# A layer's last 22 columns in three sub-blocks, with other orders at the start and at the end of a layer

## The diff under test

The last six groups of a layer become three sub-blocks of two groups (8, 8 and 6 columns), so a layer has 52 sub-blocks; the places that derived offsets and semaphore counts from a constant sub-block width now look them up. VectorE and ScalarE go through these groups in a new order. ScalarE's clears wait for the store of the node table. Four of the eight gathers of the first part of `z` are issued ahead of the fix row's scatter, four behind it. The filler products between the last groups go from 3 to 5, and the lead of the gathers in the first layer from 16 to 20 groups.

```diff
@@ -17,7 +17,8 @@
 SUP = SB * SUBS
 RING = 3
 LEAD = 8
-LEAD0 = 16
+LEAD0 = 20
+ZEARLY = 4
 HEADC = 48
 HEADM = 56
 HEAD_PACE = {16: 3, 24: 8, 32: 13, 40: 18}
...
@@ -27,7 +28,7 @@
 ROUND = 1.5 * float(1 << 23)
 SLOPE = 0.2
 WARM_UP = 16
-KEEP_WARM = 3
+KEEP_WARM = 5
 
 
 def egat_kernel(nc, x, src, dst, edge_attr, W_ni, W_nj, W_fij, W_node, attn, bias, out):
...
@@ -41,8 +42,10 @@
     T = -(-E // P)
     NG = -(-T // GT)
     NS = -(-T // SUP)
-    NB = -(-T // SB)
     GB = SB // GT
+    SUB = ([range(g, g + GB) for g in range(0, NG - 6, GB)]
+           + [range(NG - 6, NG - 4), range(NG - 4, NG - 2), range(NG - 2, NG)])
+    NB = len(SUB)
     GS = SUP // GT
     FULL = E // T
     REST = E - FULL * T
...
@@ -53,13 +56,23 @@
     CH = C * H
     UR = CH + H
     HALF = [(0, D // 2), (D // 2, C)]
-    assert NQ * NCOL == N and HD == P and FULL < P and E < P * T and NB == NS * SUBS
+    assert NQ * NCOL == N and HD == P and FULL < P and E < P * T
 
     def sup_w(s):
         return min(SUP, T - s * SUP)
 
     def sub_w(b):
-        return min(SB, T - b * SB)
+        return min(SUB[b].stop * GT, T) - sub_at(b)
+
+    def sub_at(b):
+        return SUB[b].start * GT
+
+    def sub_of(g):
+        return next(b for b in range(NB) if g in SUB[b])
+
+    def subs_to(q):
+        l, s = divmod(q, NS)
+        return l * NB + sum(sub_at(b) < (s + 1) * SUP for b in range(NB))
 
     def grp_w(g):
         return min(GT, T - g * GT)
...
@@ -70,7 +83,7 @@
 
     def scores_to(k):
         l, b = divmod(k, NB)
-        return l * NG + min((b + 1) * GB, NG)
+        return l * NG + SUB[b].stop
 
     nf_tab = nc.dram_tensor("nf_tab", (N, D), F32, kind="Internal").ap()
     ef_tab = nc.dram_tensor("ef_tab", (P * T, D), F32, kind="Internal").ap()
...
@@ -347,7 +360,7 @@
                     b = k % NB
                     eng.wait_ge(up_ready, 2 * k + 2)
                     w = sub_w(b)
-                    eng.dma_start(u_blk[:, b * SB * UR:(b * SB + w) * UR], up[k % 2][:, 0:w * UR]
+                    eng.dma_start(u_blk[:, sub_at(b) * UR:(sub_at(b) + w) * UR], up[k % 2][:, 0:w * UR]
                                   ).then_inc(u_out[k % 2], 16)
 
                 eng.dma_start(x_sb[:, :],
...
@@ -452,7 +465,7 @@
                     for t in cols:
                         q, c = l * NS + t // SUP, t % SUP
                         if c == 0 and q >= RING:
-                            eng.wait_ge(prod_done, (q - RING + 1) * SUBS)
+                            eng.wait_ge(prod_done, subs_to(q - RING))
                         n = l * NG + t // GT
                         lead = LEAD if l else LEAD0
                         if c % GT == 0 and n >= lead:
...
@@ -511,15 +524,15 @@
                     eng.indirect_dma_start(u_end[:, :], None, u_tab[:, :],
                                            bass.IndirectOffsetOnAxis(ap=end_get[:, 0:1], axis=0)
                                            ).then_inc(end_in, 16)
-                    def gather_z(a):
-                        for b in part_cols[a]:
+                    def gather_z(a, cols):
+                        for b in cols:
                             eng.indirect_dma_start(z[:, b * UR:(b + 1) * UR], None,
                                                    u_tab[:, :],
                                                    bass.IndirectOffsetOnAxis(
                                                        ap=last_idx[:, b:b + 1], axis=0)
                                                    ).then_inc(z_in[a], 16)
 
-                    gather_z(0)
+                    gather_z(0, part_cols[0][:ZEARLY])
                     eng.wait_ge(fix_clear, 16 * -(-NCOL * UR // FIXW))
                     eng.wait_ge(j, l * JS + JS)
                     eng.indirect_dma_start(fix_tab[:, :],
...
@@ -527,8 +540,9 @@
                                            u_end[:, :], None,
                                            bounds_check=N - 1, oob_is_err=False
                                            ).then_inc(u_fixed, 16)
+                    gather_z(0, part_cols[0][ZEARLY:])
                     for a in range(1, NPART):
-                        gather_z(a)
+                        gather_z(a, part_cols[a])
 
             @block.tensor
             def _(eng):
...
@@ -670,6 +684,7 @@
                 eng.activation(var, var, ACT.Sqrt).then_inc(rooted, 1)
 
                 eng.wait_ge(first_zero, 1)
+                eng.wait_ge(tab_out, 16)
                 for s in range(NS):
                     eng.dma_start(first_blk[:, s * SUP * D:(s * SUP + sup_w(s)) * D],
                                   first_st[0][:, 0:sup_w(s) * D]
...
@@ -711,7 +726,8 @@
 
                     def take_scores(g):
                         n = n0 + g
-                        k, i = l * NB + g // GB, g % GB
+                        b = sub_of(g)
+                        k, i = l * NB + b, g - SUB[b].start
                         q, a = l * NS + g // GS, g % GS
                         m = M if l < L - 1 else H
                         if i == 0 and k >= 2:
...
@@ -786,22 +802,40 @@
                     k = kl + (END - 1) // GB
                     widen(k, 2)
                     widen(k, 3)
-                    for g in range(END, NG - 1):
-                        k, i = kl + g // GB, g % GB
+                    for g in range(END, NG - 6):
                         take_xT(g)
                         take_scores(g - 1)
-                        if i == 0:
-                            weigh(k)
+                        if g == END:
+                            weigh(k + 1)
                         lower(g)
-                        if i == 0:
-                            widen(k, 0)
-                            if g < NG - 2:
-                                widen(k, 1)
-                        elif i == 1:
-                            lay_out(k - 1)
-                        elif i == 2:
-                            widen(k, 2)
-                            widen(k, 3)
+                        if g == END:
+                            widen(k + 1, 0)
+                            widen(k + 1, 1)
+                        elif g == END + 1:
+                            lay_out(k)
+                        elif g == END + 2:
+                            widen(k + 1, 2)
+                            widen(k + 1, 3)
+                    k = k + 2
+                    for g in (NG - 6, NG - 4):
+                        take_xT(g)
+                        take_scores(g - 1)
+                        lower(g)
+                        weigh(k)
+                        widen(k, 0)
+                        widen(k, 1)
+                        lay_out(k - 1)
+                        take_xT(g + 1)
+                        take_scores(g)
+                        lower(g + 1)
+                        widen(k, 2)
+                        widen(k, 3)
+                        k = k + 1
+                    take_xT(NG - 2)
+                    take_scores(NG - 3)
+                    weigh(k)
+                    widen(k, 0)
+                    lower(NG - 2)
                     take_xT(NG - 1)
                     widen(k, 1)
                     lay_out(k - 1)
...
@@ -1031,21 +1065,22 @@
 
                     def soften(b):
                         k, s, w = k0 + b, (k0 + b) % 2, sub_w(b)
-                        i = b % SUBS
-                        cb = cut_b[(q0 + b // SUBS) % 2][:, i * SB:i * SB + w]
+                        sup, c0 = divmod(sub_at(b), SUP)
+                        cb = cut_b[(q0 + sup) % 2][:, c0:c0 + w]
+                        before = sub_w(b - 1)
                         eng.wait_ge(sc_ready, scores_to(k))
                         eng.wait_ge(max_done, H * k)
                         if k >= 2:
                             eng.wait_ge(up_ready, 2 * k - 2)
                             eng.wait_ge(dbc_ready, 4 * (k - 1))
                         if b:
-                            eng.tensor_copy(mx3[s][:, 0, :], mx3[1 - s][:, SB, :]
+                            eng.tensor_copy(mx3[s][:, 0, :], mx3[1 - s][:, before, :]
                                             ).then_inc(max_begun, 1)
                         else:
                             eng.memset(mx3[s][:, 0, :], -BIG).then_inc(max_begun, 1)
                         for h in range(H):
                             eng.tensor_tensor_scan(mx3[s][:, 1:w + 1, h], cb, sc3[s][:, 0:w, h],
-                                                   mx3[1 - s][:, SB, h:h + 1] if b else -BIG,
+                                                   mx3[1 - s][:, before, h:h + 1] if b else -BIG,
                                                    ALU.add, ALU.max).then_inc(max_done, 1)
                         eng.wait_ge(max_begun, k + 1)
                         eng.wait_ge(max_done, H * k + H)
...
@@ -1062,15 +1097,16 @@
 
                     def product(b):
                         k, s, w = k0 + b, (k0 + b) % 2, sub_w(b)
-                        i = b % SUBS
```

(34 more changed lines are left out.)

## The computation

```python
f_out = f_ni[src] + f_nj[dst] + f_fij + bias
f_out = jax.nn.leaky_relu(f_out, 0.2).reshape(-1, H, D)
e = jnp.einsum('ehd,hd->eh', f_out, attn)
emax = jax.ops.segment_max(e, dst, num_segments=N)
a = jnp.exp(e - emax[dst])
denom = jax.ops.segment_sum(a, dst, num_segments=N)
a = a / denom[dst]
h = (nf @ W_node).reshape(-1, H, D)
m = h[src] * a[:, :, None]
h_out = jax.ops.segment_sum(m, dst, num_segments=N)
...
nf = nfh.mean(axis=1)      # for each of 3 layers
ef = efh.mean(axis=1)
```

## Where the time went without the edit

| what | value |
| --- | --- |
| median of 3 runs | 3929.66 us (3928.13 to 3930.08) |
| profiled execution, time and span | 3931.62 us, 3929.8 us |
| busy: PE, VectorE (DVE), ScalarE (ACT), GpSimd (POOL) | 2751.7, 2175.2, 1570.0, 2450.2 us |
| mean granted TensorE clock | 0.519 of full speed |
| row gathers, line 462 | 2418, mean 944 ns, issued every 1.25 us |
| products of 16 columns, line 1080 | 153, mean 2314 ns |

### Its profile

The page is one execution under the profiler, slowest core; times in us unless marked ns, Lnnn a source line. Parts: engine busy times, 40 slices in busy tenths (PEclk is TensorE's granted clock), DMA queues, the critical chain, the costliest instruction groups (busy, mean ns, idle before and its releaser), DMA issues.

```text
span 3929.8 us, 34602 instructions
## 1 busy us (share of the span) xinstructions
PE 2751.7 (70%) x8960; PEld 1959.8 (50%) x8960; DVE 2175.2 (55%) x5339; ACT 1570.0 (40%) x3374; POOL 2450.2 (62%) x2589
## 2 busy tenths in 40 slices
PE   2277777877778337777777777743777777777775
PEld 1155555555556325555555555532555555555553
DVE  4255665656557425655655565641556556556564
ACT  0144444444445214444444444421444444444442
POOL 5766666666663466666666666546666666666652
PEclk7555555555556555555555555555555555555555
DMA  5123232332322312323232232231222223223212
GB/s 195 44 78 109 81 106 81 102 97 82 116 78 79 105 44 81 106 82 110 88 97 90 81 117 78 83 104 44 65 98 74 89 73 101 73 73 101 70 56 91
DMA packets 131421, 345.96 MB, mean 88 GB/s; under 512 B 48156, under 2 KB 89008, under 8 KB 111652
## 3 DMA queue, kind: packets, MB, share of 16 engines
q1 hardware_dynamic: 45892, 282.18, 19.1%
q0 software_dynamic: 82496, 46.67, 7.5%
q10 hardware_dynamic: 2838, 14.91, 1.0%
HBM read 130.86 MB, written 212.74 MB: 87 GB/s over the span
## 4 chain that ended last, share of the span: by engine, by line
another core or an unknown queue 29%; PE 19%; ACT 18%; issue 16%; DVE 15%; POOL 2%; DMA 1%; DVEq 1%; ACTq 0%; SPq 0%; POOLq 0%
PE f_ps L576 9%; PE f_ps L585 6%; DVE U L1095 6%; ACT wide_ps L744 5%; ACT f_low L709 4%; ACT xT L700 4%; PE xT_ps L566 3%; ACT up L755 3%; DVE U L1080 2%; DVE rows L1018 2%; DVE lr L1029 1%; DVE mx L1047 1%; POOL edge_first L473 1%; DMA U<-fix_tab 1%
## 5 line engine op out<-in xcount | busy, mean ns | idle before, releaser
L462 POOL DMA_INDIRECT rows<-nf_tab,src_sb x2418 | 2281.7, 944 | 1221.3 <-issue 673.3
L576 PE MATMUL f_ps<-xT,w_edge 97*128 97x512 f32 x1212 | 1188.8, 1083 | 817.4 <-ACT xT L700 710.3
L585 PEld LDWEIGHTS f_ps<-w_out,lr 128*128 128x128 f32 x4836 | 1133.5, 324 | 654.2 <-issue 431.9
L1029 DVE TENSOR_TENSOR lr<-f_ps,f_low 128x512 f32<-128x512 f32 x606 | 413.6, 682 | 1447.7 <-ACT f_low L709 1188.2
L585 PE MATMUL f_ps<-w_out,lr 128*128 128x36 f32 (+1 forms) x4836 | 1036.2, 368 | 33.6 <-issue 19.1
L1095 DVE TENSOR_TENSOR_SCAN U<-wide_ps,U 128x272 f32<-128x272 f32 (+1 forms) x1224 | 795.6, 713 | 2.3 <-ACT wide_ps L744 1.8
L566 PE MATMUL xT_ps<-ident,rows 128*97 128x128 f32 x2418 | 679.5, 433 | 137.1 <-DVE rows L1018 131.0
L576 PEld LDWEIGHTS f_ps<-xT,w_edge 97*128 97x128 f32 x1212 | 308.6, 314 | 924.0 <-ACT xT L700 779.4
L722 ACT ACTIVATE sc<-f_ps 128x16 f32<-128x16 f32 x606 | 113.3, 187 | 1228.2 <-remote 978.3
L566 PEld LDWEIGHTS xT_ps<-ident,rows 128*97 128x97 f32 x2418 | 519.2, 279 | 150.4 <-issue 141.6
L700 ACT ACTIVATE xT<-xT_ps 97x512 f32<-97x512 f32 x606 | 361.0, 596 | 321.5 <-remote 144.9
(11 more groups left out here) (141 smaller groups left out, 709.8 us busy)
## 6 DMA issues: line engine op xcount, KB each, us to landing
u_tab<-up SPq DMA_DIRECT2D x150, 1088.0 KB
rows<-nf_tab,src_sb POOLq DMA_INDIRECT x2418
first_st<-edge_first SPq DMA_DIRECT2D x48, 768.0 KB
ef_tab<-ef_new SPq DMA_DIRECT2D x32, 768.0 KB
ef_st<-ef_tab SPq DMA_DIRECT2D x32, 768.0 KB
edge_first<-first_st ACTq DMA_DIRECT2D x16, 768.0 KB
ef_st<-in_edge_attr_dram SPq DMA_DIRECT2D x16, 672.0 KB
U<-fix_tab SPq DMA_DIRECT2D x3, 1062.5 KB
```

Of the source, the lines that this page charges most:

```text
L462: eng.indirect_dma_start(rows[q % RING][:, c * K:c * K + D], None, nf_tab[:, :], bass.IndirectOffsetOnAxis(ap=src_sb[:, t:t + 1], axis=0)) ...
L576: eng.matmul(f_ps[n % 3][:, 0:grp_w(g) * P], w_edge[l][:, :], xT[y][0:K, 0:grp_w(g) * P], start=True, stop=True).then_inc(f_ready, 1)
L585: mm = eng.matmul(f_ps[n % 3][:, u * m:(u + 1) * m], lr[y][:, u * P:(u + 1) * P], w_out[l][:, 0:m], start=True, stop=True)
L1029: eng.tensor_tensor(lr[y][:, 0:w], f_ps[n % 3][:, 0:w], f_low[y][:, 0:w], ALU.max).then_inc(lr_ready, 1)
```

## Forecast, written ahead of the run

Mid-layer's 17.3 us period per three groups stays untouched; only the last ten groups, each layer's serial close and the start change. Last sums 7.5, fillings 1, fix row 7, start 2, lead 0: 17.5 us less, 3912 us, range 3899 to 3925.

## Measured

Change in run time: +0.52%.

The changed kernel takes 3949.48 us (median of 8 runs, 3943.07 to 3956.39) against 3929.37 us before (8 runs). The ratio is 1.0052, 95% interval 1.0041 to 1.0063: slower by about 20 us. The profiled execution took 3953.58 us with a span of 3951.8 us, so the two traces differ by 22.0 us.

What follows compares the result with a forecast made beforehand.

Steps and rivals of the forecast that it cites:

- meets waits that bound nothing: First layer's start: the longer first lead of gathers was claimed to change nothing, 0 us.
- Last sums: Each layer's last ten groups: smaller sub-blocks shorten VectorE's scans and the product; 2.5 us less a layer, 7.5 in all.
- the slower outcome that the forecast named: Later clears slow the counting by 10 us, 8-column sums hold up each layer's last groups by 4 us: 3938 us, chance 0.04.
- Fix row: Each layer's close: scatter starts 5 us earlier; 3.3 us saved in each of two layers, about 1 last, 7 in all.
- Start: Kernel start: with clears held back the node table's store lands about 8 us sooner, mostly absorbed; 2 us saved.
- Fillings: Between each layer's last groups: five fillings may hold the clock up through the end; 1 us saved in all.

## Afterwards

### Why the prediction was wrong

**Main cause.** The first layer's lead of gathers went from 16 to 20 groups, and this was counted as 0 ("meets waits that bound nothing"). That step failed. With the lead put back alone, the changed kernel took 3933.44 us instead of 3949.48 and was level with the kernel before; with the lead raised alone, the kernel before took 3946.75 us instead of 3931.60. The wait in question is GpSimd's 4.04 us for the first transposes, until 157.09 us. GpSimd loses nothing in it that the kernel needs, and the wait ends a run of gathers. The other engines work on for 8 to 15 us beside such a run and then nearly stand still. After the change 17 gathers filled 148 to 168 us, and TensorE ran nothing; the first running maximum came at 213.0 us instead of 189.3. Four groups more are 16 gathers, at 1.25 us 20 us in all, and the measured shift is 24.4 us from the first destination scan; the other 4 us have no account. 5.6 us come back at the layer's end, where the last gather is issued at the same time as before (1222.4 and 1221.8 us) and more groups are left to run without gathers.

The parts add up. The lead is 16 us, the three sub-blocks alone cost 7 us, and the other three parts give back 5 us: 18 us. The kernel before had a median of 3929.37 us beside the changed kernel and of 3931.60 us beside these runs, and this is the rest of the 20 us.

That it is the run of gathers, and not the missing stop, was shown by adding one stop at the old place: the first transposes were back at 156.07 us, then 36 gathers ran through, TensorE and VectorE had no instruction from 188 to 208 us, and the kernel took 3954.64 us. Through what a run of gathers holds the others up stays open. A lead of 14 in the kernel before won nothing (3933.19 us against 3931.60), since the transposes cannot start before the destination scans have ended, at 155 us. That 16 was already long enough could have been read from the trace before: GpSimd's run of gathers ended at 153.0 us, the scans at 155.1. Leads between 16 and 20 were not run.

The trace before held two more hints. In the middle of a layer GpSimd issues 12 gathers and stops for 2.6 us, 17.3 us in all for three groups; TensorE, VectorE and ScalarE have done three groups' work beside them, are idle by then, and resume with that stop (in the third layer ScalarE at 3809.84, GpSimd at 3810.07, TensorE at 3811.92 us). Behind the last gathers of that layer a group took 3.5 to 4.3 us instead of 5.8, then two took 5.0 and 5.5. And at the start of the kernel, beside 40 gathers without a stop, VectorE's steps of counting went from 1.24 us apart to 11.2 us. GpSimd's wait of 9.1 us for the counting, until 87.14 us, comes behind those gathers.

**Last sums.** The forecast was 2.5 us less a layer: 3.3 us less behind the scores of group 199 (2.2 for the sums, 1.1 for the product), and by the difference 0.8 us lost ahead of them. The first part was right: from the running maximum behind group 199's scores to the `u_end` gather (issued when the last sub-block is stored) it took 17.4, 17.6 and 16.8 us instead of 20.3, 21.1 and 20.1. The second was mis-sized, at 0.8 us instead of 4.5 to 5.8 (the slower outcome that the forecast named had 4 us a layer here): from the scores of group 195 to those of group 199 it took 22.7, 22.7 and 23.3 us instead of 16.9, 17.6 and 18.8. The windows of the last layer, two stretches each, before and then after. A row gives the stretch, the busy us and instructions of PE, PEld, DVE, ACT and POOL, the granted TensorE clock, the DMA share and GB/s:

```profile
3839.00:3857.90 18.90, 16.75 (x69) 11.37 (x68) 11.56 (x23) 9.76 (x20) 0.00 (x0) 0.74 0.15 60
3857.90:3878.00 20.10, 6.86 (x22) 4.70 (x21) 16.78 (x45) 10.90 (x21) 0.00 (x0) 0.50 0.32 132
```

```profile
3863.40:3886.70 23.30, 20.08 (x77) 11.96 (x76) 17.00 (x41) 13.38 (x26) 0.00 (x0) 0.71 0.23 96
3886.70:3903.50 16.80, 5.98 (x22) 4.23 (x20) 13.49 (x45) 8.10 (x22) 0.00 (x0) 0.56 0.22 91
```

In the first stretch VectorE is busy 17.0 us instead of 11.6 and ScalarE 13.4 instead of 9.8, and the stretch is 4.4 us longer. The idle time of VectorE in it was indeed there (7.3 us before, about 5 in the forecast), but as waits between steps that depend on each other. After the change VectorE still waits 1.99, 0.79 and 2.49 us ahead of three leaky ReLUs, each time for ScalarE, so the rows don't show its own added work as what holds the stretch up. The net is 1.2 to 2.9 us more a layer; the sub-blocks alone made the kernel 7 us slower. Putting ScalarE's laying out behind the next group's work, with a lead of 16, did not shorten the stretch, whose window then read:

```profile
3841.40:3863.60 22.20, 18.87 (x78) 11.25 (x77) 16.87 (x41) 13.20 (x26) 0.00 (x0) 0.77 0.17 69
```

Which of the added pieces lengthens the stretch stays open.

**Fix row.** Right in mechanism, and near in size at the events named here: 6.3 us of 7 forecast (the forecast's own terms, 3.3, 3.3 and 1, add up to 7.6). With four gathers behind it instead of ahead, its scatter came 6.4 us behind the `u_end` gather instead of 11.2 in the first layer. VectorE's first use came 4.3 us sooner. Of this the next layer's destination scans kept 1.5 and 1.3 us (forecast 3.3 each), the kernel's end 3.5 us (forecast 1). In the first two layers GpSimd's wait ahead of the next scatter went as forecast (3.33 to 0.30 us in the first layer), and a part was lost because the gathers of `z` took longer, 36.2 instead of 34.4 us in the first layer. The trace shows how (timeline after the change):

```profile
1351.82 1.33 DVE L1266 COPY_PREDICATED z<-crosses,U 125x1056 f32<-125x1056 int32 x1 [15.83 <-DMA U<-fix_tab]
1351.95 1.98 POOL L529 DMA_INDIRECT z<-u_tab,last_idx  x1 [0.30 <-issue]
```

A gather that meets VectorE's predicated copy takes 1.98 us instead of 0.94. In the first layer four gathers took 1.6 us or more, where three had taken 1.5 to 1.6. The Trainium skill, SBUF — State Buffer, section SBUF: two separate sides, says that GpSimd and some of VectorE's instructions share a pair of ports by an exclusive lock, and that TensorE and ScalarE never wait there. These two rows fit the first half, though they show the delay and not the lock. The 20 us in which TensorE had no instruction beside 12 gathers are a standstill that such a lock would not give TensorE, and no run here names its path.

What the next layers made of the earlier scans is another matter: from the first destination scan to the first running maximum they took 7.4 and 5.1 us longer than before, and this was in no term of the forecast (see the last section).

**Start.** Right in mechanism: the node table's store landed 7.3 us sooner (8 forecast), and 0.7 us was kept (2 forecast). Over all traces the first destination scan came at 145.3 to 147.6 us in the four kernels with the later clears and at 146.8 to 148.3 us in the four without, 1.3 us apart on average. The slower outcome that the forecast named, in which the clears slow the counting by 10 us, did not occur: the counts were stored at 95.85 us instead of 96.48. That outcome was added up wrongly as well: 10 and three times 4 us against gains of 17.5 us give 3934 us, not 3938.

**Fillings.** 1 us forecast for five filler products instead of three, not isolated. With three and with five of them in otherwise like last groups, the stretch from group 195 to 199 was 22.5, 21.8 and 22.5, and 22.4, 22.7 and 21.8 us: no difference to be seen.

### What to carry to other kernels

A wait of an engine that runs ahead need not be loss; ask what the others do in it and behind it. Before letting a gather engine run further ahead, look at the windows in which it runs without a stop, and at what the others do in just those. And idle time between dependent steps is not free room by itself: here 5.4 us more of VectorE's work and 3.6 us more of ScalarE's, put into a stretch in which VectorE was idle for 7.3 us, made it 4.4 us longer.

### What was not expected of the hardware

- While GpSimd issued indirect gathers back to back (one each 1.25 us), TensorE, VectorE and ScalarE worked on for 8 to 15 us and then came almost to a standstill, in the extreme 20 us with no instruction on TensorE and VectorE. The DMA engines had a share of 0.07 there, so their bandwidth is not the reason. The DMA records of that kernel have no load of instructions from 112 to 208 us either, although engines resumed at 179.2 and 203.0 us. Whether semaphores or something else come late, the traces do not say.
- A layer starts in a quick or in a slow way. From the first destination scan to the first running maximum, the second and third layers took 71 to 73 us or 76 to 80 us, and the slow starts have destination scans 0.7 to 2.1 us apart. In the kernels with four gathers of `z` behind the fix row 7 of 8 such starts were slow, in the others 1 of 8. A part is made up in the 48 sub-blocks behind it, and the changed kernel lost 3.0 and 2.3 us in these layers, the last sums included. So the four gathers behind the fix row may cost at the next layer's start what they save ahead of it. This wasn't isolated.
